# Power attention: the decay by a loaded gate row and a mask on GpSimd, formed two pairs ahead

### Which function is being tuned?

```python
log_g = jax.nn.log_sigmoid(6.906768 + qkvg[..., QKV:])
q = _rope(q)
k = _rope(k)
log_G = jnp.repeat(jnp.cumsum(log_g, axis=1), r, axis=2).transpose(0, 2, 1)
s = jnp.einsum('bthd,bshd->bhts', q, k) * scale
logits = DEG * jnp.log(jnp.abs(s) + 1e-30) + log_G[:, :, :, None] - log_G[:, :, None, :]
mask = jnp.tril(jnp.ones((T, T), dtype=bool))
logits = jnp.where(mask, logits, -jnp.inf)
m = jax.lax.stop_gradient(jnp.max(logits, axis=-1, keepdims=True))
a = jnp.exp(logits - m)
a = jnp.where(mask, a, 0.0)
num = jnp.einsum('bhts,bshd->bthd', a, v)
den = jnp.sum(a, axis=-1).transpose(0, 2, 1)
y = num / (den[..., None] + 1e-06)
mu = jnp.mean(y, axis=-1, keepdims=True)
var = jnp.mean((y - mu) ** 2, axis=-1, keepdims=True)
y = (y - mu) / jnp.sqrt(var + 1e-09) * ln_w
return y.reshape(B, T, hq * d) @ w_proj
```

### What does the change do?

The gate sums stay in f32. `gate_sums` turns them to rows and stores them in DRAM, and in the loop the SyncE queue loads the row of a pair, repeated on all 128 partitions, into a ring of four tiles. ScalarE takes the exponential of whole block rows from there into one of two decay tiles, for the pair after the next, behind its copies of q and k. GpSimd then sets the masked half of the four diagonal blocks to zero. `spread` and `mask`, the split in bf16 and their tables are gone. The order of the remaining work on VectorE, ScalarE and TensorE is as before, with the loop written out for an even and an odd pair. In ScalarE's loop, shown here for one pair, the part for the other pair is alike.

```diff
-MASKED = -1.0e30
-
-GATE_PARTS, GATE_PART = 3, 32
-GATE_ROWS = GATE_PARTS * GATE_PART
+
+GATE_RING = 4
...
-        gate_all = net.sbuf("pa_gate_all", [GATE_ROWS, B * S], BF16, ctx)
-        gate_sums(net, held, gate, neg_gate_all, gate_all)
-        attend(net, held, xt_all, neg_gate_all, gate_all)
+        gate_t = net.sbuf("pa_gate_t", [KV, B * S], F32, ctx)
+        gate_rows = net.nc.dram_tensor("pa_gate_rows", (KV, B * S), F32, kind="Internal").ap()
+        gate_stored = net.sem("pa_gate_stored", ctx)
+        gate_sums(net, held, gate, neg_gate_all, gate_t, gate_rows, gate_stored)
+        attend(net, held, xt_all, neg_gate_all, gate_rows, gate_stored)
...
+                for b in range(B):
+                    sp.wait_ge(row_kept, b + 1)
+                    sp.dma_start(gate_rows[:, b * S:(b + 1) * S], gate_t[:, b * S:(b + 1) * S]).then_inc(gate_stored, 16)
...
-                link(pool.memset(parts[:, :, :], 0.0))
...
-                    act.activation(gate_all[:, b * S:(b + 1) * S], row_ps[b % 2][:, :], ACT.Copy).then_inc(row_kept, 1)
+                    act.activation(gate_t[:, b * S:(b + 1) * S], row_ps[b % 2][:, :], ACT.Copy).then_inc(row_kept, 1)
...
-                link(dve.tensor_copy(rest[:, :, :], sums[:, :, :]))
-                for z in range(GATE_PARTS):
-                    part = parts[:, :, z * GATE_PART:z * GATE_PART + KV]
-                    link(dve.tensor_copy(part_b[:, :, :], rest[:, :, :]))
-                    link(dve.tensor_copy(part, part_b[:, :, :]))
-                    link(dve.tensor_tensor(rest[:, :, :], rest[:, :, :], part, ALU.subtract))
...
-                        last = pe.transpose(row_ps[b % 2][:, t * P:(t + 1) * P], parts[:, b * TB + t, :], net.ident[:, :])
+                        last = pe.transpose(row_ps[b % 2][:, t * P:(t + 1) * P], sums[:, b * TB + t, :], net.ident[:, :])
...
-        decay = sb("decay", [P, SCORE_W])
+        gate_row = [sb(f"gate_row{u}", [P, S]) for u in range(GATE_RING)]
+        decay = [sb(f"decay{u}", [P, SCORE_W]) for u in range(2)]
...
-                net.clear_retired(sp)
+                sp.wait_ge(gate_stored, 16 * B)
+                for h in range(heads):
+                    b, g = divmod(h, KV)
+                    c["decay_made"].wait(sp, h + 1 - GATE_RING)
+                    sp.dma_start(gate_row[h % GATE_RING][:, :], gate_rows[g:g + 1, b * S:(b + 1) * S].broadcast_to([P, S])
+                                 ).then_inc(gate_loaded[h % GATE_RING], 16)
+                    if h == GATE_RING - 1:
+                        net.clear_retired(sp)

...
+                def mask_diagonal(h):
+
+                    c["decay_made"].wait(pool, h + 1)
+                    rows = decay[h % 2]
+                    for both in (rows[:, 0:2 * S].rearrange("p (z w) -> p z w", z=2)[:, :, 0:P],
+                                 rows[:, SCORE_AT[3]:SCORE_AT[3] + 2 * P].rearrange("p (z w) -> p z w", z=2)):
+                        last = pool.affine_select(out=both, in_=both, compare_op=ALU.is_ge, fill=0.0, base=0,
+                                                  pattern=[[0, 2], [1, P]], channel_multiplier=-1)
+                    c["decay_ready"].by(last)
...
+                for h in range(-4, heads + 1, 2):
+                    if there(h - 1):
+                        add_eps(h - 1)
+                        power(h - 1)
+                        normalise(h - 1)
+                    if there(h + 2):
+                        mask_diagonal(h + 2)
+                    if there(h):
+                        add_eps(h)
+                        power(h)
+                        normalise(h)
+                    if there(h + 3):
+                        mask_diagonal(h + 3)
...
-                def decay_off(h):
+                def make_decay(h):

                     b, g = divmod(h, KV)
-                    c["spread"].wait(act, h + 1)
-                    c["weighed_z"].wait(act, h)
-                    for i in range(TB - 1):
-                        at = block_at(i, i + 1)
-                        last = act.activation(decay[:, at:at + (TB - 1 - i) * P], g_ps[:, (i + 1) * P:],
-                                              ACT.Exp, bias=neg_gate_all[:, b * TB + i, g:g + 1], scale=0.5)
-                    c["decay_off"].by(last)
-
-                def decay_diagonal(h):
-                    b, g = divmod(h, KV)
-                    c["masked"].wait(act, h + 1)
+                    act.wait_ge(gate_loaded[h % GATE_RING], 16 * (h // GATE_RING + 1))
+                    c["weighed_z"].wait(act, h - 1)
                     for i in range(TB):
                         at = block_at(i, i)
-                        last = act.activation(decay[:, at:at + P], g_ps[:, i * P:(i + 1) * P],
+                        last = act.activation(decay[h % 2][:, at:at + (TB - i) * P], gate_row[h % GATE_RING][:, i * P:],
                                               ACT.Exp, bias=neg_gate_all[:, b * TB + i, g:g + 1], scale=0.5)
-                    c["decay_ready"].by(last)
-
-                def keep_qk(h):
+                    c["decay_made"].by(last)
+
+                def keep_q(h):
...
                     if there(h):
                         square(h, "z")
                     if there(h + 1):
-                        decay_off(h + 1)
-                        keep_qk(h + 1)
-                        decay_diagonal(h + 1)
+                        keep_q(h + 1)
+                        keep_k(h + 1)
+                    if there(h + 2):
+                        make_decay(h + 2)
                     if there(h):
                         keep_o(h)
+                    if there(h + 1):
...
-                def spread(h):
-
-                    b, g = divmod(h, KV)
-                    c["decay_ready"].wait(pe, h)
-                    c["y_copied"].wait(pe, h - 2)
-                    c["spread"].by(pe.matmul(g_ps[:, :], select_b[:, g, :], gate_all[:, b * S:(b + 1) * S], start=True, stop=False,
-                                             skip_group_check=True))
...
-                def mask(h):
-                    c["decay_off"].wait(pe, h + 1)
-                    c["masked"].by(pe.matmul(g_ps[:, :].rearrange("p (t s) -> p t s", t=TB), ident_b[:, :],
-                                             mask_b[:, :].unsqueeze(1).broadcast_to([P, TB, P]), start=False, stop=True,
-                                             skip_group_check=True))
...
-                for h in range(-1, heads + 2):
+                for h in range(-2, heads + 2, 2):
                     if there(h):
                         score(h, "y")
-                    if h % 2 == 0:
-                        if there(h - 1):
-                            turn_o(h - 1)
-                        if there(h + 1):
-                            project(h + 1)
-                        if there(h):
-                            score(h, "z")
-                        if there(h - 2):
-                            turn_y(h - 2)
-                        if there(h):
-                            value(h, (0, 1))
-                        if there(h + 1):
-                            spread(h + 1)
-                        if there(h):
-                            value(h, (3,))
-                        if there(h + 1):
-                            turn_qk(h + 1)
-                        if there(h):
-                            value(h, (2,))
-                        if there(h + 1):
-                            mask(h + 1)
-                        if there(h):
-                            turn_top(h)
-                        if there(h + 1):
-                            score(h + 1, "x")
-                        if there(h):
-                            turn_o(h)
-                    else:
-                        if there(h + 1):
-                            project(h + 1)
-                        if there(h - 2):
-                            turn_y(h - 2)
-                        if there(h):
-                            score(h, "z")
-                        if group(h - 3):
-                            output_group(h - 3, h)
-                        if there(h + 1):
-                            spread(h + 1)
-                            turn_qk(h + 1)
-                        if there(h):
-                            value(h, (0,))
-                        if there(h + 1):
-                            mask(h + 1)
-                        if there(h):
-                            value(h, (1,))
-                            turn_top(h)
-                        if there(h + 1):
-                            score(h + 1, "x")
-                        if there(h):
-                            value(h, (3, 2))
+                    if there(h - 1):
+                        turn_o(h - 1)
+                    if there(h + 1):
+                        project(h + 1)
+                    if there(h):
+                        score(h, "z")
+                    if there(h - 2):
+                        turn_y(h - 2)
```

(164 more changed lines are left out.)

16 lines of the change are left out of this document (4 added, 12 removed).

### What does the profiler show before the change?

How to read it: one execution, slowest core, us unless ns; L and a number is a source line. 1 busy time by engine, 2 the same in 40 slices (tenths; PEclk the granted TensorE clock), 3 DMA queues, 4 the chain that set the end, 5 groups by cost and what they waited for, 6 DMA issues and landing times. The chain is left out here.

```text
span 1854.4 us, 29762 instructions
## 1 busy us (share of the span) xinstructions
PE 1470.8 (79%) x9556; PEld 1070.6 (58%) x9556; DVE 1260.0 (68%) x2690; ACT 1073.6 (58%) x2666; POOL 651.0 (35%) x650
## 2 busy tenths in 40 slices
PE   3699648946994237946999999999999999985790
PEld 3599613446994227934556555555555555555790
DVE  5665368566553765553888888888888888875541
ACT  5366456563663334633676667667776667654460
POOL 0387374004863725260112222222212222220526
PEclk8699869976997557956999999999999999995895
DMA  6122421011221232210000000000000000001223
GB/s 207 36 69 75 149 53 26 1 52 35 72 74 47 74 99 59 57 47 1 1 1 1 1 1 1 1 1 1 1 1 1 1 1 1 1 1 46 57 57 91
DMA packets 74792, 69.48 MB, mean 37 GB/s; under 512 B 12192, under 2 KB 66992, under 8 KB 74384
## 3 DMA queue, kind: packets, MB, share of 16 engines
q1 hardware_dynamic: 61456, 40.55, 7.1%
q0 software_dynamic: 13184, 27.03, 6.0%
HBM read 42.63 MB, written 24.90 MB: 36 GB/s over the span
## 5 line engine op out<-in xcount | busy, mean ns | idle before, releaser
L622 POOL DMA_INDIRECT m_xg<-xn_rows,m_row_of x220 | 246.3, 1119 | 399.2 <-POOLq L457 299.4
L666 ACT ACTIVATE m_hid<-m_h_ps,m_wb 128x128 f32<-128x128 f32 x880 | 251.8, 369 | 127.7 <-PE m_h_ps L692 127.1
L640 DVE COPY m_wb<-l_experts 128x1156 f32 x220 | 178.9, 815 | 163.8 <-DVE m_ys L652 150.1
L692 PE MATMUL m_h_ps<-m_xg_t,m_wb 128*128 128x128 f32 x1760 | 239.2, 280 | 0.3
L1573 ACT ACTIVATE pa_a<-pa_a 128x1024 f32<-128x1024 f32 (+1 forms) x192 | 175.6, 915 | 102.5 <-DVE pa_a L1476 100.2
L700 PE MATMUL m_y_ps<-m_wb,m_hid 128*128 128x128 f32 x1760 | 233.7, 276 | 1.4 <-ACT m_hid L666 1.4
L1552 POOL TENSOR_TENSOR pa_y_rstd<-pa_sq_sum,pa_head_eps 128x8 f32<-128x8 f32 x64 | 12.9, 201 | 629.8 <-DVE pa_sq_sum L1516 629.8
L1476 DVE SCALAR_TENSOR_TENSOR pa_a<-pa_s_ps,pa_decay 128x1024 f32<-128x1024 f32 (+1 forms) x192 | 196.9, 1039 | 43.9 <-PE pa_o_ps L1707 25.2
L692 PEld LDWEIGHTS m_h_ps<-m_xg_t,m_wb 128*128 128x128 f32 x1760 | 220.7, 197 | 0.9 <-issue 0.9
L700 PEld LDWEIGHTS m_y_ps<-m_wb,m_hid 128*128 128x128 f32 x1760 | 215.1, 193 | 2.1 <-ACT m_hid L666 2.1
L1692 PE MATMUL pa_s_ps<-pa_q_t,pa_k_t 64*128 64x512 f32 (+3 forms) x1024 | 191.5, 472 | 0.9 <-ACT pa_k_t L1606 0.9
(11 more groups left out here) (272 smaller groups left out, 2819.4 us busy)
## 6 DMA issues: line engine op xcount, KB each, us to landing
y_slots<-m_ys SPq DMA_DIRECT2D x220, 64.0 KB, 1.5
l_experts<-in_l_experts_dram SPq DMA_DIRECT2D x2, 4624.0 KB, 15.4
xn_rows<-m_nm_xn SPq DMA_DIRECT2D x24, 256.0 KB, 2.3
m_xg<-xn_rows,m_row_of POOLq DMA_INDIRECT x220
stream<-in_x_dram SPq DMA_DIRECT2D x8, 256.0 KB, 4.5
m_yl<-y_slots,m_slot_of POOLq DMA_INDIRECT x128, 2.5
xn_rows<-m_cm_xn SPq DMA_DIRECT2D x8, 256.0 KB, 2.2
out_dram<-stream SPq DMA_DIRECT2D x8, 256.0 KB, 2.4
```

What stands on the lines that cost most here:

```text
L622: pool.indirect_dma_start(xg[j % R][:, :], None, net.xn_rows, bass.IndirectOffsetOnAxis(ap=row_of[:, j:j + 1], axis=0)).then_inc(gathered[ ...
L640: c["w_ready"].by(dve.tensor_copy(wb[j % W_RING][:, :], flat(experts.weights[:, bass.ds(e, 1), :])))
L666: last = act.activation(hid[j % 2][:, k, :], h_ps[j % 2][:, k, :], ACT.Gelu, bias=wb[j % W_RING][:, B1_AT + k:B1_AT + k + 1])
L692: last = pe.matmul(h_ps[j % 2][:, k, :], wb[j % W_RING][:, k * P:(k + 1) * P], xg_t[j % 2][:, :], start=True, stop=True, skip_group_check= ...
```

### How long did it take before?

| | before |
|---|---|
| median of 3 runs | 1860.29 us (1856.07 to 1860.47) |
| the profiled execution | 1856.25 us, its span 1854.4 us |
| mean granted TensorE clock | 0.87 of full speed |
| TensorE busy | 1470.8 us (79%) |
| VectorE busy | 1260.0 us (68%) |
| ScalarE busy | 1073.6 us (58%) |
| GpSimd busy | 651.0 us (35%) |
| attention loop, in the trace | from 864.95 us; two pairs take 24.52 us |

### What was expected?

Only changes to VectorE's waits for TensorE were taken to count: 0.65 less 0.32 us for two pairs, 10.5 us over 32, less 3 us in the gate stage, giving 1867 us, range 1851 to 1880.

### Faster or slower?

Change in run time: +0.26%.

The change made the kernel 0.26% slower: 1863.98 us as the median of 12 runs (1860.82 to 1866.26) against 1859.26 us for the kernel before (12 runs, 1856.07 to 1861.5), a ratio of 1.0026 with a 95% interval of 1.0017 to 1.0035. The forecast was 1867 us. In the profile after, TensorE has 45 us less to do than before and ScalarE 20 us less, and the span is still longer.

The account below looks back on a forecast made before the run.

Parts of the forecast that it names:

- even pairs: Loop over the pairs: exponentials of about 1.8 us ahead of the copy of o make VectorE's score wait 0.65 us longer.
- odd pairs: Loop over the pairs: without the mask matmul, TensorE turns the maxima earlier, a gain of 0.32 us per odd pair.
- gate stage: Ahead of the loop: loses the bf16 split and a 2.7 us memset, gains a serial store and load; 3 us saved.
- no gain at this place: Even pairs: the turn already starts as soon as VectorE's maximum is there, so removing the mask matmul gains nothing.
- The sum: Loop: 0.65 us lost less 0.32 us gained is 0.33 us more for two pairs, 10.5 us over 32.
- the band of 0.3%: Whole kernel: a time within 0.3% of the kernel before, chance 0.22, beside faster 0.26 and slower 0.52.
- What was rightly left out: Loop: POOL's two selects a pair fit into its 9 us of idle time; a 256 KB load every 12 us is light.
- The other side: Loop: exponentials take nearer 1.3 us or the copy of o has slack, leaving odd pairs' gain alone: 1848 us; faster 0.26.

### Why was the prediction right, and where its sizes were off?

- **The main cause.** The kernel became 0.26% slower, 1863.98 against 1859.26 us, because ScalarE now does more ahead of its copy of o in even pairs. There stood four exponentials of 128x128 in 1.14 us, with the others further ahead; now all of a pair's decay stands there, in 1.92 us. TensorE turns o before it makes the second group of scores, and VectorE stands still until those come: 1.12 us instead of 0.39 in each even pair, 23 us over 32. Shorter waits in odd pairs (15 us) and a shorter gate stage (4 us) win most of that back. That the exponentials' place is the cause was shown by swapping them with the copy of o. The kernel then took 1838.47 us, beside 1857.76 us for the kernel before in the same series: 1.0% less than before the change and, on that scale, 23 us less than the changed kernel. The wait went back to 0.37 us. Moving only the last exponential behind the copy gave 1853.18 us in that series and a wait of 0.83 us.
- **Even pairs, size.** The prediction put this wait 0.65 us longer; it grew by 0.73. It took the exponentials for 1.8 us, scaled from the shapes that read PSUM (581 ns for 384 wide, 369 for 128). From SBUF they took 723, 599, 492 and 385 ns, and the four together 1.92 us. The Trainium skill, page "ScalarE: Activation LUTs", section "What ACT_TABLE_LOAD costs", gives an activation with a pointer as bias about 280 ns and 0.833 ns an element, with 93 ns of overlap back to back; an estimate by that page is 1.91 us for the four, and the trace agrees.
- **Odd pairs.** The prediction said that the mask's matmul, in TensorE's order ahead of the turn of the maxima, was in the way, and that its removal saves 0.32 us. The mechanism held: with one such matmul put back, and nothing reading it, the kernel took 1876.74 us, 14 us more than the changed kernel on the same scale, and the wait rose from 0.61 to 1.09 us. The size was too small by a third; it measured 0.48 us. The mis-sized term was the distance from the mask's start to the next matmul's start (0.32 us). It leaves out what such a matmul costs ahead of itself. The whole distance from the first value matmul to the turn is what counts, 2.12 us before the change (1216.38 to 1218.50) and 1.65 us after. With the matmul in place, its start came 1.02 us after the first value matmul's and the second value group took 0.80 us to the turn; if that group takes the same without it, the first takes 0.85 us. So about 0.17 us lie ahead of the matmul, which is an estimate, and 0.31 behind its start. In even pairs the prediction expected no gain at this place, and the wait for the turned maxima was 0.60 us before and after.
- **The sum, and some luck.** For two pairs the forecast was 0.33 us more (0.65 less 0.32), and 0.25 us was measured (0.73 less 0.48), 24.78 us against 24.52. The loop as a whole grew by 8.9 us where 10.5 had been forecast. Both sizes were too small, by 0.08 and 0.16 us, and because one is taken from the other the sum came out closer than its larger error; that part is luck.
- **The gate stage.** It was put at 3 us saved and came out at 3.9 us, from 32.18 to 28.33 us between the first memset and the first score matmul. No run takes its parts one by one. In the trace after there is no split in bf16 and no memset of 2.66 us, and the gate sums are turned 10.9 us into the stage instead of 16.3; of these 5.4 us about 1.5 are lost again before the first scores, where ScalarE waits 3.2 us for the first gate row.
- **The total and the chances.** In sum the forecast was 7.5 us slower, or 1867 us; the medians moved by 4.7 us. (From the median known at the time, 1860.29 us, the sum gives 1868.) A slowdown had the largest chance, 0.52, but a change of 0.26% lies inside the band of 0.3% that had 0.22: the direction was right, and the effect about as small as the forecast could tell from none. The range of 1851 to 1880 us also held a small gain.
- **What was rightly left out.** Without the loads in the loop and without GpSimd's selects, so without the right gate rows and the mask of the diagonal blocks, the kernel took 1864.33 us, the same as with them. TensorE's granted clock was 1.00 from 1000 to 1400 us before and after, so it had no part. The Trainium skill, page "SBUF — State Buffer", section "SBUF: two separate sides", says that VectorE and GpSimd can block each other at a port that they share, when VectorE reads two operands from SBUF or is in a faster mode. In the trace after, the selects of an even pair (0.77 us from 1211.32 us) fall into VectorE's wait of 1.12 us, and those of an odd pair (0.77 us from 1224.16 us) lie beside the multiply of the scores, which has one of its operands in PSUM; that multiply takes 1219 ns on average, as before.
- **The other side.** The prediction's strongest way to a gain was that the exponentials take nearer 1.3 us, or that the copy of o had slack, which would leave 1848 us. The exponentials took 1.92 us, and the copy had no slack: before the change it ended at 1207.97 us, TensorE began to turn o at 1208.01 us, and the scores ahead of it ended at 1208.07 us.

### What carries over to other kernels?

Work that no longer depends on the step in hand is not thereby free: look at what stands behind it in the order of the engine that does it. Here a block of 1.92 us that nobody needed for another pair delayed a copy of 0.6 us that TensorE and VectorE stood waiting for, and swapping the two took 23 us off the changed kernel. When a loop alternates between two orders, sum the waits of each by itself; 0.73 lost and 0.48 gained look like no change in an average.

### What did the runs show that had not been expected?

- A bf16 matmul of 128x512 between two f32 groups cost TensorE 0.48 us, more than the 0.39 us of its own row and more than the 0.32 us to the next start. Why it costs something ahead of its own start was not measured; the weight loads idle for 0.81 us ahead of it, and the profile names no releaser for that.
- ScalarE's exponentials take 16 to 24 ns more from SBUF (385, 492, 599 ns) than from PSUM (369, 468, 581 ns) in the same shapes, with output in SBUF in both.
- A row broadcast to 128 partitions, 256 KB every 12.4 us, lands in 3.3 us (median) and slows no engine of the loop: with the loads and the selects left out VectorE's two waits came to 68.7 and 41.5 us, against 68.6 and 41.5.
